# Attention units with the side task between two chunks, a shared ring of four PSUM banks, and q and k split on GpSimd

**Profiler page.** How to read it: one execution, slowest core, us unless ns; L and a number is a source line. 1 busy time by engine, 2 the same in 40 slices (tenths; PEclk the granted TensorE clock), 3 DMA queues, 4 the chain that set the end, 5 groups by cost and what they waited for, 6 DMA issues and landing times. The chain is left out here.

```text
span 1219.0 us, 23854 instructions
## 1 busy us (share of the span) xinstructions
PE 1082.6 (89%) x7032; PEld 425.5 (35%) x7032; DVE 868.1 (71%) x1855; ACT 755.6 (62%) x1471; POOL 263.8 (22%) x225
## 2 busy tenths in 40 slices
PE   4899999998998999899999989999998798679970
PEld 1122233332332333233323323332222465457650
DVE  3888787876777787778868777878851659983216
ACT  3067777776776777677767767776767554124334
POOL 4100202020211102020202101020000012778655
PEclk9999999999999999999999999999999899889995
DMA  4815152442425251523424351523000650014236
GB/s 136 211 37 149 49 135 89 88 127 51 127 55 157 53 136 62 116 88 88 127 51 127 69 148 49 136 79 88 2 11 1 181 173 1 1 46 102 28 70 222
DMA packets 100167, 111.77 MB, mean 92 GB/s; under 512 B 14160, under 2 KB 84048, under 8 KB 100048
## 3 DMA queue, kind: packets, MB, share of 16 engines
q1 hardware_dynamic: 95056, 103.37, 31.6%
q0 software_dynamic: 4992, 6.82, 2.9%
HBM read 57.53 MB, written 51.84 MB: 90 GB/s over the span
## 5 line engine op out<-in xcount | busy, mean ns | idle before, releaser
L599 DVE TENSOR_REDUCE neg_max<-max_ps 128x1 f32<-128x512 f32 x1024 | 649.2, 681 | 200.1 <-PE max_ps L366 199.8
L477 ACT ACTIVATE probs<-exp_ps 128x512 f32<-128x512 f32 x1024 | 542.6, 604 | 241.0 <-PE exp_ps L385 239.8
L375 PE MATMUL exp_ps<-q_main,k_main 64*128 64x512 bf16 x1024 | 353.0, 385 | 29.6 <-issue 13.6
L366 PE MATMUL max_ps<-k_main,q_main 64*128 64x512 bf16 x1024 | 367.5, 395 | 6.5 <-DMA k_tail<-qk_rows 5.3
L385 PE MATMUL exp_ps<-q_tail,k_tail 64*128 64x512 bf16 x1024 | 347.7, 380 | 0.7 <-DMA q_tail<-max_part 0.7
L396 PE MATMUL pv_ps<-probs,v_ones 128*32 128x512 f32 x2048 | 275.4, 610 | 7.9 <-ACT out_raw L530 7.9
L375 PEld LDWEIGHTS exp_ps<-q_main,k_main 64*128 64x128 bf16 x1024 | 79.1, 94 | 403.6 <-ACT probs L477 331.5
L259 POOL TENSOR_TENSOR rest<-whole,part 128x512 f32<-128x512 f32 x32 | 37.0, 1155 | 604.2 <-ACT whole L492 604.2
L366 PEld LDWEIGHTS max_ps<-k_main,q_main 64*128 64x128 bf16 x1024 | 96.0, 94 | 59.7 <-DVE neg_max L599 23.0
L385 PEld LDWEIGHTS exp_ps<-q_tail,k_tail 64*128 64x128 bf16 x1024 | 95.8, 95 | 29.5 <-DMA q_tail<-max_part 1.2
L1170 ACT ACTIVATE hidden<-h_ps,fb_sb 128x512 f32<-128x512 f32 x64 | 43.7, 688 | 46.6 <-PE h_ps L1016 46.5
(11 more groups left out here) (166 smaller groups left out, 913.0 us busy)
## 6 DMA issues: line engine op xcount, KB each, us to landing
qk_rows<-part SPq DMA_DIRECT2D x96, 384.0 KB, 3.9
q_main<-qk_rows SPq DMA_DIRECT2D x64, 256.0 KB
k_main<-qk_rows SPq DMA_DIRECT2D x64, 256.0 KB
x_stage<-in_L_attn_x POOLq DMA_DIRECT2D x16, 256.0 KB, 4.3
z<-in_L_attn_x SPq DMA_DIRECT2D x16, 256.0 KB, 5.1
x_rows<-z SPq DMA_DIRECT2D x16, 256.0 KB, 2.4
sum_rows<-z SPq DMA_DIRECT2D x16, 256.0 KB, 2.8
z<-sum_rows SPq DMA_DIRECT2D x16, 256.0 KB, 5.5
```

The costliest lines, as they stand in the source:

```text
L366: nc.tensor.matmul(max_ps[:, n % BANKS, :], q_main[c][rows, pair, t * P:(t + 1) * P], k_main[c][rows, pair, :], start=True, stop=True).the ...
L375: nc.tensor.matmul(exp_ps[:, n % BANKS, :], k_main[c][rows_of(j % 2), 2 * g + j // 2, t * P:(t + 1) * P], q_main[c][rows_of(j % 2), 2 * g ...
L477: nc.scalar.activation(probs[u % 2][:, j, :], exp_ps[:, n % BANKS, :], ACT.Exp, scale=SCALE).then_inc(exp_done, 1)
L599: nc.vector.tensor_reduce(neg_max[pair // HP][:, parity_of(slot), pair % HP, t:t + 1], max_ps[:, n % BANKS, :], AX.X, ALU.max, negate=True ...
```

**Starting point.**

| what | before |
|---|---|
| median of three runs | 1217.81 us (1217.72 to 1217.9) |
| profiled execution: its time, its span | 1220.66 us, 1219.0 us |
| TensorE (PE) busy | 1082.6 us (89%) |
| VectorE (DVE) busy | 868.1 us (71%) |
| ScalarE (ACT) busy | 755.6 us (62%) |
| GpSimd (POOL) busy | 263.8 us (22%) |
| largest groups: row maxima (DVE) | 649.2 us, x1024 |
| exponentials (ACT) | 542.6 us, x1024 |
| value product (PE) | 275.4 us, x2048 |

**Reference program.**

```python
def _L0_attn_ref(x, w_qkv, w_out):
    qkv = jnp.einsum('bse,ef->bsf', x, w_qkv)
    qkv = qkv.reshape(b, s, 3, H, D).transpose(2, 0, 3, 1, 4)
    q, k, v = (qkv[0], qkv[1], qkv[2])
    scores = jnp.einsum('bhsd,bhtd->bhst', q, k) * scale
    attn = jax.nn.softmax(scores, axis=-1)
    out = jnp.einsum('bhst,bhtd->bhsd', attn, v)
    out = out.transpose(0, 2, 1, 3).reshape(b, s, e)
    return jnp.einsum('bse,ef->bsf', out, w_out)
...
x = _layernorm(x + _L0_attn_ref(x, w_qkv, w_out), axis=-1)
x = _layernorm(x + _L0_ffn_ref(x, ...), axis=-1)
```

**Patch.** Four things change together. The units' order on TensorE becomes two heads, side task, two heads, value product (the transpose of the maxima stays behind the second pair of heads). The bank of the side tasks joins the three score banks in a ring of four, whose places are dealt out in order of use. For batches 2 and up GpSimd makes all the three parts of q and k from one fp32 copy by ScalarE, in four steps; before, ScalarE made the first and second parts. The loop over batches is written out. q, proj and k move one unit later.

```diff
-    AT = {"xT": 1, "norm3": 2, "outT": 3, "max1": 4, "q": 5, "proj": 6, "k": 7, "norm0": 9, "v": 10,
+    AT = {"xT": 1, "norm3": 2, "outT": 3, "max1": 4, "q": 6, "proj": 7, "k": 8, "norm0": 9, "v": 10,
           "norm1": 11, "max0": 12, "norm2": 14}
...
+    RING = []
+    for u in range(UNITS):
+        n = GROUP * u
+        task = [("misc", u)] if u in TASK else []
+        late = TASK.get(u, "").startswith("max")
+        RING += [("exp", n), ("exp", n + 1)] + ([] if late else task) + [("exp", n + 2), ("exp", n + 3)] + (task if late else [])
...
+    def last_in_bank(b, place):
+
+        place -= RING_BANKS
+        while b > 0 or place >= 0:
+            of = b if place >= 0 else b - 1
+            kind, i = RING[place % len(RING)]
+            if kind == "exp" or has(TASK[i], of):
+                return kind, of, i
+            place -= RING_BANKS
+        return None, 0, 0
...
-        for b in (0, 1):
-            body(b, b % 2, b)
-        with engine.Fori(1, BATCH // 2 - 1) as i:
-            for c in (0, 1):
-                body(2 * i + c, c, None)
-        for b in (BATCH - 2, BATCH - 1):
-            body(b, b % 2, b)
+        for b in range(BATCH):
+            body(b, b % 2)
...
+            pool.wait_ge(misc_rd, tasks_before(b - 2, AT["q" if qk == 0 else "k"]) + 1)
+            pool.wait_ge(parts_out, 32 * PARTS * b)
+            pool.wait_ge(parts_done, 2 * (b - 1) + qk + 1)
+            nc.gpsimd.tensor_copy(part[qk][:, 0, :], whole[qk][:, :]).then_inc(part1_done, 1)
+            pool.wait_ge(part1_done, 2 * (b - 2) + qk + 1)
+            rest(b, qk)
+            pool.wait_ge(rest_done, 2 * b + qk + 1)
+            nc.gpsimd.tensor_copy(part[qk][:, 1, :], rest_[qk][:, :]).then_inc(part2_done, 1)
+            part3(b, qk)
...
+        def claim(b, place):
+
+            kind, of, i = last_in_bank(b, place)
+            if kind == "exp":
+                pe.wait_ge(exp_done, TILES_B * of + i + 1)
+            elif kind == "misc":
+                pe.wait_ge(misc_rd, tasks_before(of, i) + 1)
...
-            nc.tensor.matmul(exp_ps[:, n % BANKS, :], k_main[c][rows_of(j % 2), 2 * g + j // 2, t * P:(t + 1) * P],
+            claim(b, exp_place[n])
+            nc.tensor.matmul(exp_bank(n), k_main[c][rows_of(j % 2), 2 * g + j // 2, t * P:(t + 1) * P],
...
+                chunk(b, c, u, 0, ahead)
+                if task and not task.startswith("max"):
+                    side_task(b, c, u, task)
+                chunk(b, c, u, 1, ahead)
+                if task.startswith("max"):
+                    side_task(b, c, u, task)
                 if u > 0:
                     pv(b, c, u - 1)
```

More of the change, by code:

```diff
@@ L59, in attention @@
     whole = [sb(f"whole{i}", [P, S], F32) for i in range(2)]
-    rest = [sb(f"rest{i}", [P, S], F32) for i in range(2)]
+    rest_ = [sb(f"rest{i}", [P, S], F32) for i in range(2)]
     q_main = [sb(f"q_main{i}", [P, PAIRS, S], BF16) for i in range(2)]
@@ L160, in has, with tasks_before, batches @@
         return True
[L162 to L168, removed]
+    def tasks_before(b, u):
+        n = sum(1 for v in TASK if v < u and has(TASK[v], b))
+        if b >= 1:
+            late = 3 if b == BATCH - 1 else 0
             return 12 * b + 5 - late + n
         return PRO + n
-    def batches(engine, body):
-        for b in (0, 1):
-            body(b, b % 2, b)
-        with engine.Fori(1, BATCH // 2 - 1) as i:
-            for c in (0, 1):
-                body(2 * i + c, c, None)
-        for b in (BATCH - 2, BATCH - 1):
-            body(b, b % 2, b)
+    def batches(body):
+        for b in range(BATCH):
+            body(b, b % 2)
+    end = tasks_before(BATCH - 1, UNITS)
     @block.sync
@@ L251, in _, with rest, part3 @@
             nc.gpsimd.memset(v_ones[b][:, :, :, :], 1.0).then_inc(v_ones_set, 1)
-        def split(b, qk):
[L254 to L265, removed]
+        def rest(b, qk):
+            nc.gpsimd.tensor_tensor(rest_[qk][:, :], whole[qk][:, :], part[qk][:, 0, :], ALU.subtract).then_inc(rest_done, 1)
+        def part3(b, qk):
+            pool.wait_ge(part2_done, 2 * b + qk + 1)
+            nc.gpsimd.tensor_tensor(part[qk][:, 2, :], rest_[qk][:, :], part[qk][:, 1, :],
+                                    ALU.subtract).then_inc(parts_done, 1)
+        def split(b, qk):
+            pool.wait_ge(misc_rd, tasks_before(b - 2, AT["q" if qk == 0 else "k"]) + 1)
[7 more added lines that the diff above has]
+            part3(b, qk)
         def sum_z(b, c):
             pool.wait_ge(load_z[c], 8 * (b - c) + 16)
-            pool.wait_ge(attn_kept, b + 1)
-            if not isinstance(b, int) or b >= 1:
+            pool.wait_ge(misc_rd, end + 3 if b == BATCH - 1 else tasks_before(b + 1, AT["proj"]) + 1)
+            if b >= 1:
                 pool.wait_ge(stats_done, b)
@@ L279, in _, with body @@
             for qk in (0, 1):
-                split(b, qk)
+                pool.wait_ge(misc_rd, 4 * b + qk + 2)
+                if b == 1:
+                    pool.wait_ge(parts_done, qk + 1)
+                rest(b, qk)
             for qk in (0, 1):
-                split3(b, qk)
-        def body(b, c, known):
-            if known is None or known < BATCH - 2:
+                part3(b, qk)
+        def body(b, c):
+            if b < BATCH - 2:
                 pool.dma_start(x_stage[c][:, :, :], x_tok[b + 2]).then_inc(load_x[c], 16)
             for qk in (0, 1):
-                if known is None or known < BATCH - 2:
+                if b < BATCH - 2:
                     split(b + 2, qk)
-                    split3(b + 2, qk)
-                if qk == 0 and (known is None or known > 0):
+                if qk == 0 and b > 0:
                     sum_z(b - 1, 1 - c)
-        batches(pool, body)
+        batches(body)
         sum_z(BATCH - 1, 1)
@@ L310, in t_xT, with t_qk @@
+        def t_xT(b, c, bank):
+            pe.wait_ge(load_x[c], 8 * (b - c) + 16)
             for t in range(ST):
-                last = nc.tensor.transpose(misc_ps[:, t * P:(t + 1) * P], x_stage[c][:, t, :], ident[:, :])
+                last = nc.tensor.transpose(bank[:, t * P:(t + 1) * P], x_stage[c][:, t, :], ident[:, :])
             last.then_inc(misc_wr, 1)
-        def t_qk(b, c, count, qk):
-            misc_turn(count)
-            nc.tensor.matmul(misc_ps[:, :], w_qkv[:, qk * E:(qk + 1) * E], xT[c][:, :],
+        def t_qk(c, bank, qk):
+            nc.tensor.matmul(bank, w_qkv[:, qk * E:(qk + 1) * E], xT[c][:, :],
@@ L317, in t_qk, with t_v, t_max @@
                              start=True, stop=True).then_inc(misc_wr, 1)
[L319 to L320 removed]
+        def t_v(c, bank):
             for t in range(ST):
[L322 removed]
+                last = nc.tensor.matmul(bank[:, t * P:(t + 1) * P], xT[c][:, t * P:(t + 1) * P],
                                         w_qkv[:, 2 * E:3 * E], start=True, stop=True)
             last.then_inc(misc_wr, 1)
[L326 removed]
+        def t_max(b, half, bank):
@@ L362, in score_max @@
             n = 2 * (ST * pair + t) + slot
-            if not isinstance(b, int) or b > 0 or n >= BANKS:
+            if b > 0 or n >= BANKS:
                 pe.wait_ge(max_done, TILES_B * b + before_bank(n))
@@ L391, in pv @@
             pe.wait_ge(exp_done, TILES_B * b + GROUP * u + GROUP)
-            if t == 0 and (not isinstance(b, int) or (b, g) != (0, 0)):
+            if t == 0 and (b, g) != (0, 0):
                 pe.wait_ge(raw_done, NG * b + g)
@@ L402, in _ @@
             n = 4 * b
[L403 to L407, removed]
+            for i, product in enumerate(("xT", "q", "k", "v")[:4 if b == 0 else 3]):
+                pe.wait_ge(misc_rd, n + i)
+                if product == "xT":
+                    t_xT(b, b, spare_bank)
+                elif product == "v":
+                    t_v(b, spare_bank)
+                else:
+                    t_qk(b, spare_bank, 0 if product == "q" else 1)
         for pair in range(LEAD // 2):
@@ L414, in _, with chunk @@
             if pair == HP:
-                t_max(0, 0, PRO - 1)
-        def body(b, c, known):
+                pe.wait_ge(misc_rd, PRO - 1)
+                t_max(0, 0, spare_bank)
+        def chunk(b, c, u, i, ahead):
+            t = u % 2 * 2 + i
+            score_exp(b, c, u, 2 * i)
+            if ahead is not None:
+                score_max(*ahead, t, 0)
+            score_tail(b, c, u, 2 * i)
+            score_exp(b, c, u, 2 * i + 1)
+            if ahead is not None:
+                score_max(*ahead, t, 1)
+            score_tail(b, c, u, 2 * i + 1)
@@ new lines, in side_task @@
+        def side_task(b, c, u, task):
+            claim(b, task_place[u])
+            bank = task_bank(u)
+            if task == "xT":
+                t_xT(b + 2, c, bank)
+            elif task == "q":
+                t_qk(c, bank, 0)
+            elif task == "k":
+                t_qk(c, bank, 1)
+            elif task == "v":
+                t_v(1 - c, bank)
+            elif task == "max0":
```

(161 more changed lines are left out.)

147 lines of the change are left out of this document (42 added, 105 removed).

**After the run.** The edit saved 8.3% of the run time.

The changed kernel takes 1116.56 us (1115.84 to 1117.09), against 1217.86 us before (1217.81 in the table is the median of the first three of four runs): a ratio of 0.9166, 95% interval [0.915, 0.9182], or 101.3 us less. The span of the profiled execution falls from 1219.0 to 1114.8 us. Nearly all of it is the attention part: from the first value product to the last transpose of the value sums it lasted 943.17 - 68.80 = 874.4 us before and lasts 841.93 - 69.85 = 772.1 us after. The expert layer's first matmul starts at 952.1 us before (later than the 930 given above) and at 850.8 after; from there to the end it is 266.9 and 264.0 us.

The account below looks back on a forecast made before the run. TensorE sets the pace until, at about 2.9 or 2.3 us a unit, VectorE at 95% busy bounds it. The 860 us attention loop loses about 80, restarts' 13.6 included; the last 290 stay: 1135 us, range 1095 to 1180.

Parts of the forecast that it names:

- the wait for a score bank: In each attention unit, the fourth head's product waits 0.53 us for ScalarE to free the first head's bank.
- The gain of a unit: Four banks give back some 0.45 us per attention unit, leaving TensorE about 2.9 us with a task, 2.3 without.
- a unit's six pairs of score products: Score products on TensorE: six pairs at 0.21 us would need about 1.3 us a unit.
- eleven products ahead of the wait: In a unit's scores, the first eleven products start within about 0.9 us, before the fourth head's 0.53 us wait.
- The discount for VectorE: Attention loop: VectorE at 95% busy turns 60 us into 51, so a tenth is gained, not TensorE's 15%.
- the tenth: The attention loop, some 860 us, shrinks by a tenth, about 80 us.
- The loop's restarts: Issue waits of 13.6 us in the attention loop vanish when batches are written out, counted within the 80 us.
- ScalarE's relief: In the attention loop ScalarE loses four copies a batch and stays below 95% busy; four exponentials take 2.06 us.
- The danger named for the other side: Late split delays stack loads and maxima rows; TensorE waits over 5 us in 16 batches, ending near 1235; slower 0.07.
- GpSimd's four steps: The longer split chain of q and k on GpSimd: four steps of 1.07 us each, starting one unit later.

**Why the prediction was right, and which terms were off.**

The measured 1116.56 us lies inside the forecast range of 1095 to 1180, 18 us below the 1135 named as likeliest. The mechanism was right. Two sizes in the sum were wrong, and as they pulled in opposite directions, the nearness of 1135 is in part luck.

**The main cause is the wait for a score bank, as forecast.** In the kernel before, the fourth head's score had to wait in every unit (four heads by one tile of 128 key tokens) of the attention part until ScalarE had read the first head's score out of one of the three banks (0.53 us of weight-load idle). With the written-out batches and GpSimd's split kept, but with the separate banks and the old order put back, the kernel took 1202.45 us; with the new order alone 1146.53, with the ring alone (and ScalarE's and VectorE's old orders with it) 1138.0, with both 1116.56. So ring and order carry 85.9 us of the gain, and either alone gives more than half of that: they are two cures for one wait. A side task (a transpose or a projection for another stage) between the chunks (the first and the second two heads of a unit) gives ScalarE time to free the bank, but helps only units that have such a task. A fourth bank helps all units, but puts the side task's result into the same ring, where it must be read soon.

The other steps are small: writing out the batches alone gave 7.6 us (1212.8 against 1220.44), and the rest of the change without ring and order 10.4 more. All three make 103.9 us; the 2.6 over the measured 101.3 are a difference of the kernel before itself, which took 1220.44 us beside these variants and 1217.86 beside the change. Moving q, proj and k one unit later was in every variant of the changed kernel and was not tried alone.

**The gain of a unit was forecast too large.** 0.45 us was forecast, and units at 2.9 us with a task and 2.3 without; measured were 0.32 us, and units at 3.09 and 2.50. The forecast took a unit's six pairs of score products in 1.3 us; in a unit with a task they come as two chunks of 0.75 us. Pairs start 0.21 to 0.23 us apart in the trace. The Trainium skill, "TensorE: Matmul & The Clock Gate", Part 1, gives 215.7 ns between starts of 512-column matmuls at the full clock, and the trace agrees. Three pairs of about 0.22 us leave some 0.1 us of each chunk for the change to the next block, and that was left out. In units without a task VectorE holds 2.50 us, with its four maxima of 2.48 us. (The forecast also read eleven products ahead of the wait; the timeline has nine, and three behind it. The sum counts all twelve and is not touched by this.)

**The discount for VectorE was too large, and its sum does not give it.** The forecast let the attention part shrink by 80 us, a tenth of 860, because VectorE would be full at 95% of its time. But 48.28 busy us at 95% are 51 of 60, which is 15% less and as much as the forecast allowed TensorE; the tenth has no working. The part shrank by 102.3 of 874.4 us, 11.7%. VectorE ended at 53.79 busy us of 60, or 90%. It does hold TensorE up, but only in the six units of a batch with nothing between their chunks. With the forecast's own terms, 256 x 0.45 us and 13.6 us for the loop, the gain would have been 129 us; the discount took off 49 where 28 were needed.

**The loop's restarts were sized from the wait alone.** The forecast took the 13.6 us of issue waits. The batches at the five restarts were 19.4 us long over the others, because in four of them TensorE came back from the wait at half its clock: these four were 4.1 to 4.4 us long, the one at the full clock 2.5. Yet the kernel before with its batches written out and nothing else gained only 7.6 us: each unit got 0.06 us longer, since the exponentials started later and the bank wait with them. In the changed kernel that wait is gone, and its units are filled by TensorE or VectorE.

**Not foreseen:** ScalarE's copy of the value sums moved forward as well, and one unit a batch no longer waits for it (3.41 to 2.88 us with the batches written out), about 8.5 us. TensorE's waits for this copy at the value product were 7.9 us in the kernel before and 9.1 with the batches written out, and the changed kernel has none. The size is read from the traces of two kernels that differ in more than this copy; it was not tried alone.

**ScalarE's relief was worth nothing measurable.** With the split of q and k given back to ScalarE and its parts ready in time the kernel took 1118.65 us.

**The danger named for the other side is real, but did not come.** SyncE issues DMAs in program order: the stack loads bring the parts of q and k back from DRAM, and the rows of maxima go into q's tail stack behind them. The forecast feared that a late split would make the stack loads late and the rows with them, and that TensorE would wait. With the split on ScalarE and k's second part one unit later, exactly that happened, and the kernel took 1176.69 us: TensorE waited 43.1 us for the rows, in 15 waits of up to 3.8 us, and the lower clock behind some of them came on top. In the changed kernel, the last stack load was issued at 544.31 us (0.48 us long), and the rows were issued at 546.89, as soon as the maxima were ready: 2.1 us to spare. GpSimd's four steps were forecast at 1.07 us each, 4.28 in all; the two casts take 0.61 and the two subtractions 1.16, 3.54 in all. That 0.7 us is less than the 2.1 to spare, so this size did not decide it.

**What to carry to other kernels.**

When an engine waits once in each unit for a buffer that another engine frees, look for both cures: one more buffer, or other work put between the fill and the refill; compare what each leaves over, since a buffer shared with other tasks is held as long as their slowest reader. Price the written-out form of a loop in the units as well as at the restarts. And before a chain is moved between engines, ask which transfers queue behind its last step: here the engine did not matter, and making the last part one unit later cost 58 us (1176.69 against 1118.65).

**What the runs showed of the hardware that was not expected.**

A loop's turn cost more than its wait. Five stretches of 2 us around one turn, in the kernel before (busy us of PE, PEld, DVE, ACT, POOL; granted clock, DMA share, GB/s):

```profile
278.00:280.00 2.00, 0.77 (x8) 0.00 (x0) 1.00 (x2) 0.59 (x2) 0.00 (x0) 1.00 0.36 82
280.00:282.00 2.00, 0.18 (x1) 0.10 (x1) 0.00 (x0) 0.00 (x0) 0.00 (x0) 0.95 0.58 148
282.00:284.00 2.00, 2.00 (x11) 1.21 (x11) 1.35 (x3) 1.10 (x2) 0.00 (x0) 0.50 0.83 240
284.00:286.00 2.00, 2.00 (x14) 0.30 (x12) 1.28 (x2) 1.29 (x3) 0.00 (x0) 0.70 0.81 177
286.00:288.00 2.00, 1.96 (x14) 0.77 (x13) 1.67 (x3) 1.46 (x4) 0.00 (x0) 1.00 0.60 99
```

TensorE stood still for 3.05 us, and then ran at a granted clock of 0.50, the lower of its two levels (1.2 of 2.4 GHz), where a score product took 0.63 us instead of 0.38; that batch was 4.4 us long over the others. Of the loop's five turns four went like this, each with 3.4 us at 0.50 behind a wait of 2.55 to 3.05 us. Behind the fifth, a wait of 2.40 us, the clock stayed at 1.00, and that batch was 2.5 us long over the others.

The same code ran a little slower written out. The exponentials started 0.41 us behind the start of the first tail product inside the loop and 0.47 us behind it with the batches written out, and a unit without a task took 2.82 and 2.88 us. The first batches of the kernel before, which stand outside its loop, show units of 2.88 us as well. What makes the difference was not tried.

On GpSimd a cast of 128x512 from fp32 to bf16 took 0.61 us, a subtraction of the same size 1.16.
